# More of the first FFN inside the oscillator recurrence, and no filling matmuls on zeros in it

## The chip, the cores and the metric

The kernel runs on the 8 cores of one Trainium2 chip. Each core takes one of the 8 batch items and never talks to another. The metric is the device time in microseconds of the slowest core; lower is better.

## The reference, cut to what matters

```python
def _rk4_step(q, p, drive, coupling, bias):       # one step: four derivative evaluations
    dq1, dp1 = _derivative(q, p, drive, coupling, bias)
    ...
    q_next = q + DT / 6.0 * (dq1 + 2 * dq2 + 2 * dq3 + dq4)
    ...
def _derivative(q, p, drive, coupling, bias):
    i_couple = jnp.tanh(q) @ coupling.T           # 512 x 512
    dq = q - q ** 3 / 3.0 - p + drive + i_couple + bias
    dp = EPSILON * (q + ALPHA - BETA * p)
    return (dq, dp)
def _L0_ffn_ref(x, W1, W2, W3):                   # hidden size 2048
    hidden = jax.nn.silu(jnp.einsum('bsd,hd->bsh', x, W1)) * jnp.einsum('bsd,hd->bsh', x, W3)
    hidden = fwht(hidden)                         # Walsh-Hadamard transform
    return jnp.einsum('bsh,dh->bsd', hidden, W2)
...
x = x + _L0_ffn_ref(_L0_cond_ref(cond, cond, x, coupling, bias), W1, W2, W3)   # recurrence over the 256 rows of x, then FFN 1
x = x + _L1_ffn_ref(_L1_cond_ref(x, ...), ...)    # 16-head attention, then 8 experts, 2 per token
```

Per core: 256 dependent Runge-Kutta steps on a state of 512 numbers, an FFN on the 256 resulting rows, attention, and an FFN of experts.

## The kernel before

The 512 state values lie as 128 partitions x 4. `oscillator` runs all 256 steps as straight code, each engine with its own program, tied by counting semaphores. There is no planner: each engine's order is the order in which its code is written.

A step t has four stages s = 0 to 3. In each, TensorE multiplies the coupling matrix with the change of tanh since the step's main value (`Tl`, L419 and L178, 16 tiles), VectorE (DVE) hands it the cubic term's change in two halves (`phi`, L428, multiplied by a scaled identity at L183), and ScalarE (ACT) takes tanh and square of the sum. VectorE then writes the next stage's start into PSUM (the "seed", L435, and L544 for stage 0). GpSimd (POOL) does the linear part: `leak` (L569, L570) forms W from M and ND; L579 to L584 form the rows R that L432 needs in stage 1; L586 and L587 write the finished row into `X`, the FFN's input; L589 to L594 prepare stage 3 and the next step.

The coupling with the main value (`main_ps`, L211, 32 tiles of 64 columns) for the next step is cut by `MAIN` over stages 0 to 2: 8, 12 and 12 tiles. In the last stage VectorE adds the drive of the next step to it (ND, L537), clips M (L539), forms `late` (L541) and seeds (L544).

What is left of each engine's time within a step is used for the FFN behind it. One slot on VectorE per stage, `spare(t, s)`, lies between the R rows and the seed; it holds one 128x128 operation: a fold of the Walsh-Hadamard transform into the down weights (`butterfly`, L385, 256 of them on RD, all SBUF; one in stage 1 of steps 4 to 129, then also in stage 2), the low half of the fp16 split of the up weights (L398, stage 2 of steps 2 to 129), or a piece of the FFN for the first 128 tokens, whose 16 hidden chunks start from step 130 on, 7 steps apart (`gate_at`). TensorE has one slot behind each stage. What of it is not used there is filled by `warm_up` (L218): matmuls on zeros, 256 columns behind stage 0 of every step and 384 + 256 behind stage 3.

`ffn` then does the rest: for each of 16 chunks, gate and up projections of the last 128 tokens (24 matmuls of 128 columns), the split of the down weights (L698 on ScalarE, L731 on VectorE), the 128-wide Hadamard factor, and the down projection of all 256 tokens (6 matmuls of 512 columns). Meanwhile GpSimd prepares weights for the attention (`prepare`, L1285 to L1301).

## Time and profile before

| | |
|---|---|
| median of 3 runs (lowest, highest) | 1314.87 us (1309.78, 1318.65) |
| profiled execution, its own time | 1315.94 us |
| its span, slowest core (core 5) | 1314.2 us; the other cores 1291.7 to 1311.2 us |
| recurrence, core 5 | about 14 to 1052.6 us |
| first FFN block, core 5 | 1052.6 to 1103 us |
| attention and experts, core 5 | 1103 to 1314.2 us |

The cores differ by up to 22 us, in the part behind the recurrence; the metric takes the slowest. All rows below are of core 5, except where a group names core 1.

### The profile page before, as it was taken

How to read it: one execution, taken by the hardware profiler on the slowest of the kernel's cores; microseconds unless marked ns; L12 is line 12 of the kernel's file. 1: busy time of each engine (PE TensorE's matmuls, PEld its weight loads, DVE VectorE, ACT ScalarE, POOL GpSimd, SP SyncE). 2: the span in 40 equal slices, each digit the busy share in tenths (PEclk: the TensorE clock that was granted, in tenths of full speed). 3: DMA queues.
4: the chain of work that ended last, by engine and by line, in shares of the span. 5: the costliest groups of instructions: out<-in, count | busy, mean ns of one | idle time of the engine just before them, and what ended most of it. 6: DMA issues, size and time to landing. Idle time of an engine off the chain costs nothing. (4 is left out here: it accounts for less than half of the span.)

```text
span 1314.2 us, 81327 instructions; the slowest of 8 cores (1291.7 to 1314.2 us)
## 1 busy us (share of the span) xinstructions
PE 1246.0 (95%) x30053; PEld 1049.0 (80%) x30053; DVE 1194.7 (91%) x12180; ACT 574.6 (44%) x4566; POOL 547.9 (42%) x2618
## 2 busy tenths in 40 slices
PE   8999999999999989999999999999999988699898
PEld 6788888888888878888888888888888864456665
DVE  6999999999999989999999999999999974687775
ACT  4444444444444434444444444444444343577542
POOL 2445555555555445554455554555544440011100
PEclk9999999999999999999999999999999999765688
DMA  3310000000000020000000000000000001940000
GB/s 103 99 54 21 21 20 21 21 21 21 21 21 21 20 71 5 5 4 5 5 5 4 5 5 5 4 5 5 5 5 4 5 3 44 295 174 2 1 1 17
DMA packets 13024, 38.52 MB, mean 29 GB/s; under 512 B 3664, under 2 KB 8528, under 8 KB 11856
## 3 DMA queue, kind: packets, MB, share of 16 engines
q1 hardware_dynamic: 12624, 33.32, 8.4%
q8 instruction: 235, 3.85, 1.2%
q14 instruction: 165, 1.35, 0.3%
HBM read 30.70 MB, written 2.62 MB: 25 GB/s over the span
## 5 line engine op out<-in xcount | busy, mean ns | idle before, releaser
L178 PE MATMUL osc_state<-osc_Tl,osc_CW 128*128 128x48 f16 x16384 | 618.0, 184 | 26.4 <-issue 5.5
L178 PEld LDWEIGHTS osc_state<-osc_Tl,osc_CW 128*128 128x128 f16 x16384 | 507.9, 96 | 132.2 <-DVE osc_Tl L419 91.8
L295 ACT ACTIVATE osc_T<-osc_state 128x2 f32<-128x2 f32 x2046 | 329.4, 172 | 603.3 <-PE osc_state L183 603.3
L211 PE MATMUL osc_main<-osc_Th,osc_CW 128*128 128x64 f16 x8192 | 376.7, 192 | 3.8 <-DVE osc_CW L345 3.0
L183 PE MATMUL osc_state<-osc_phi,osc_ID 128*128 128x2 f16 x2048 | 332.2, 172 | 2.8 <-DVE osc_phi L428 1.8
L298 ACT ACTIVATE osc_square<-osc_state 128x2 f32<-128x2 f32 x2046 | 324.6, 167 | 0.0
L419 DVE TENSOR_TENSOR osc_Tl<-osc_T,osc_Th 128x2 f16<-128x2 f32 x2048 | 310.4, 157 | 8.3 <-ACT osc_T L295 7.8
L211 PEld LDWEIGHTS osc_main<-osc_Th,osc_CW 128*128 128x128 f16 x8192 | 313.6, 97 | 4.5 <-DVE osc_CW L345 3.5
L424 DVE SCALAR_TENSOR_TENSOR osc_cube<-osc_square,osc_state 128x2 f32<-128x2 f32 x1536 | 226.3, 149 | 0.0
L183 PEld LDWEIGHTS osc_state<-osc_phi,osc_ID 128*128 128x128 f16 x2048 | 195.8, 96 | 14.3 <-DVE osc_phi L428 4.0
L589 POOL TENSOR_TENSOR osc_before<-osc_cube,osc_R 128x4 f32<-128x4 f32 x256 | 59.4, 232 | 330.8 <-DVE osc_R L432 330.8
L432 DVE SCALAR_TENSOR_TENSOR osc_R<-osc_state,osc_R 128x4 f32<-128x4 f32 x1536 | 184.6, 152 | 1.0 <-issue 0.6
L428 DVE TENSOR_TENSOR osc_phi<-osc_cube 128x2 f16<-128x2 f32 x1024 | 151.4, 153 | 0.9 <-DVE osc_cube L424 0.6
L218 PE MATMUL osc_warm<-osc_zero 128*128 128x256 f16 (+2 forms) x601 | 145.8, 292 | 0.0
L183 PE MATMUL osc_state<-osc_diff,osc_ID 128*128 128x2 f16 x512 | 87.3, 171 | 0.0
L435 DVE SCALAR_TENSOR_TENSOR osc_state<-osc_cube,osc_R 128x4 f32<-128x4 f32 x512 | 83.3, 163 | 2.2
L428 DVE TENSOR_TENSOR osc_phi<-osc_cubic,osc_base 128x2 f16<-128x2 f32 x512 | 83.9, 167 | 0.0
L594 POOL TENSOR_TENSOR osc_base<-osc_cube,osc_line 128x4 f32<-128x4 f32 x255 | 51.4, 202 | 77.6 <-DVE osc_cube L424 77.6
L428 DVE TENSOR_TENSOR osc_phi<-osc_cube,osc_before 128x2 f16<-128x2 f32 x512 | 76.2, 154 | 1.0 <-issue 1.0
L455 DVE SCALAR_TENSOR_TENSOR osc_diff<-osc_q,osc_line 128x2 f16<-128x2 f32 x512 | 75.8, 148 | 0.0
L450 DVE SCALAR_TENSOR_TENSOR osc_cubic<-osc_square,osc_q 128x2 f32<-128x2 f32 x510 | 73.4, 147 | 0.1
L444 DVE TENSOR_SCALAR osc_q<-osc_state 128x2 f32<-128x2 f32 x510 | 72.5, 146 | 0.4 <-ACT osc_square L298 0.2
(174 smaller groups left out, 1958.8 us busy)
## 6 DMA issues: line engine op xcount, KB each, us to landing
stage<-w_up SPq DMA_DIRECT2D x16, 512.0 KB, 4.2
RU<-moe_up SPq DMA_DIRECT2D x4, 2048.0 KB, 23.1
RD<-moe_down SPq DMA_DIRECT2D x1, 4096.0 KB, 42.7
RD<-w_down SPq DMA_DIRECT2D x1, 3584.0 KB, 15.8
qk<-qkv_qkp SPq DMA_DIRECT2D x16, 128.0 KB, 2.4
osc_coupS<-coup SPq DMA_DIRECT2D x1, 1024.0 KB, 5.9
wst<-w_qkv SPq DMA_DIRECT2D x1, 768.0 KB, 8.6
osc_Dr<-drive SPq DMA_DIRECT2D x1, 512.0 KB, 6.8
```

Of the source, the lines that this page charges most:

```text
L178: return pe.matmul(state[:, 2 * par + m // 2, o:o + WARM], CW[:, 0, k, m * P:(m + 1) * P], Tl[:, par, k:k + 1].to_broadcast([P, WARM]), st ...
L183: return pe.matmul(bank_half(par, h), ID[:], changes[:, half[h]], start=False, stop=False, skip_group_check=True)
L211: ins = pe.matmul(main_ps[:, m * LANE:m * LANE + 64], CW[:, wp, k, m * P:(m + 1) * P], Th[:, t % 2, k:k + 1].to_broadcast([P, 64]), start= ...
L218: return pe.matmul(warm[:, 0:columns], zero[:, 0:P], zero[:, 0:columns], start=True, stop=True)
L295: act.activation(T[:, 1 + t % 2 if s == 0 else 0, half[h]], source(h), ACT.Tanh, scale=unit).then_inc(tanh_ready, 1)
L298: act.activation(square[:, half[h]], source(h), ACT.Square, scale=(FINE * unit ** 3 / 3) ** 0.5).then_inc(square_ready, 1)
L419: dve.tensor_tensor(Tl[:, s % 2, half[h]], T[:, 1 + t % 2 if s == 0 else 0, half[h]], Th[:, t % 2, half[h]], ALU.subtract).then_inc(delta_ ...
L424: return dve.scalar_tensor_tensor(cube[:, s % 2, half[h]], square[:, half[h]], -linear * UNIT[s - 1], bank_half(1 - s % 2, h), ALU.add, AL ...
L428: dve.tensor_tensor(phi[:, half[h]], now[:, half[h]], then[:, half[h]], ALU.subtract).then_inc(phi_ready, 1)
L432: return dve.scalar_tensor_tensor(halves(out), bank(1 - s % 2), factor * UNIT[s - 1], halves(row), ALU.mult, ALU.add)
L435: dve.scalar_tensor_tensor(bank(1 - s % 2), halves(now), -IDW, halves(rest), ALU.mult, ALU.add).then_inc(seed_ready, 1)
L455: dve.scalar_tensor_tensor(diff[:, half[h]], now_q[:, half[h]], -(DIFF + FINE) * UNIT[3], line[:, half[h]], ALU.mult, ALU.add).then_inc(di ...
```

## The change

- `warm_up` is called only before the first step; the fills on zeros within the steps are gone.
- `MAIN` is now 6, 14 and 12 tiles. Behind the third group two matmuls of 4 columns add the drive of the next step (`DrS`, an fp16 split of the drive made once before the loop). VectorE's last stage reads `main_ps` directly for `late`; ND becomes a copy behind the seed, for GpSimd alone, with a semaphore of its own (`nd_ready`).
- GpSimd's first operation of a step waits for the second `phi` of stage 0 instead of for q.
- A new slot `spare(t, 0)`, between `part` and the seed of stage 0. Butterflies go into the slots of stages 0 and 1 (steps 4 to 131) instead of stage 1 alone.
- The FFN chunks of the first 128 tokens go every 4 steps; the split of the down weights (steps 132 to 196) and the down projection of these 128 tokens (from step 138) move into the steps. From step 203 on, the gate and up projections and the Hadamard factor of 64 more tokens, a chunk every 3 steps.
- `ffn` has 64 tokens to project, no weight split, and the down projection of 128 tokens (3 matmuls of 512 columns per chunk).
- The coupling matrix and the drive are loaded into columns of RD that are not yet in use, in pieces of 512 and 256 bytes. The first load of `w_down` is 8 of 32 groups instead of 4.

```diff
-MAIN = (0, 8, 20, 32)
+MAIN = (0, 6, 20, 32)
...
-GATE_FIRST, GATE_EVERY = 130, 7
+GATE_FIRST, GATE_EVERY = 130, 4
+LATER = 192
+LATER_FIRST, LATER_EVERY = 203, 3
+SPLIT_FIRST = 133
+DOWN_FIRST = 138
...
                 if last == len(tiles):
+                    if t == 1:
+                        pe.wait_ge(drive_split, 2)
+                    if t:
+                        for part in range(2):
+                            ins = pe.matmul(main_sums, ID[:], DrS[:, part, t], start=False, stop=(part == 1),
+                                            skip_group_check=True)
                     ins.then_inc(main_ready, 1)
...
+            def down_early(c, first, last):
+
+                products = [(cols, hp, wp) for cols in range(2) for hp, wp in ((0, 0), (0, 1), (1, 0))]
+                if first == 0:
+                    pe.wait_ge(wd_lo, 4 * (c + 1))
+                    pe.wait_ge(mix_ok, c + 1)
+                for i in range(first, last):
+                    cols, hp, wp = products[i]
+                    pe.matmul(acc0[:, cols * 256:cols * 256 + 256], mix0[:, c, hp, :], WD[:, c, wp, cols * 256:cols * 256 + 256],
+                              start=(c == 0 and i == 0), stop=(c == HC - 1 and i == 5), skip_group_check=True)
...
                     if s == 0:
-                        warm_up(256)
+                        fill_first(t)
...
-                    elif s < 3:
-                        warm_up(384)
-                    elif t < LAST:
...
-                        if not filled:
-                            warm_up(384)
-                            warm_up(256)
+                    elif s == 3 and t < LAST:
+                        fill_last(t)
...
+                act.activation(WD[:, c, 0, cols], RD[:, c, cols], ACT.Copy, scale=WS).then_inc(wd_hi, 1)
...
-                elif (s == 1 or t >= GATE_FIRST) and t >= 4 and own.level < BUTTERFLY * GROUPS:
+                elif s < 2 and t >= 4 and own.level < BUTTERFLY * GROUPS:
                     butterfly()
...
+                spare(t, 0)
                 own.wait(n)
                 seed(0, cubic[:], part[:])
...
                 dve.wait_ge(main_ready, t + 2)
-                n_nd = own.mark(dve.tensor_tensor(ND[:], main_sums, Dr[:, t + 1], ALU.add))
+                n = own.mark(dve.scalar_tensor_tensor(late[:], cube[:, 1], -IDW, main_sums, ALU.mult, ALU.add))
                 own.wait(n_m)
                 dve.tensor_scalar(M[:], Mu[:], CS * (SHIFT + CLAMP), CS * (SHIFT - CLAMP), ALU.min, ALU.max).then_inc(m_ready, 1)
-                own.wait(n_nd)
-                n = own.mark(dve.scalar_tensor_tensor(late[:], cube[:, 1], -IDW, ND[:], ALU.mult, ALU.add))
                 own.wait(n)
                 dve.wait_ge(m_ready, t + 2)
                 dve.tensor_tensor(bank(0), halves(late[:]), halves(M[:]), ALU.add).then_inc(seed_ready, 1)
+                dve.tensor_copy(ND[:], main_sums).then_inc(nd_ready, 1)
...
-                pool.wait_ge(q_ready, t + 1)
+                pool.wait_ge(phi_ready, 2 * STAGES * t + 2)
...
             def down(c):
-                pe.wait_ge(down_lo, c + 1)
                 pe.wait_ge(mix_lo, c + 1)
-                for tt, hidden in enumerate((mix0[:, c], mix[:, c % 2])):
-                    for n, (hp, wp) in enumerate(((0, 0), (0, 1), (1, 0))):
-                        last = pe.matmul(acc_ps[tt][:, :], hidden[:, hp, :], WD[:, c, wp, :],
-                                         start=(c == 0 and n == 0), stop=(c == HC - 1 and n == 2), skip_group_check=True)
+                for n, (hp, wp) in enumerate(((0, 0), (0, 1), (1, 0))):
+                    last = pe.matmul(acc1[:, :], mixL[:, c, hp, :], WD[:, c, wp, :],
+                                     start=(c == 0 and n == 0), stop=(c == HC - 1 and n == 2), skip_group_check=True)
...
-            def down_low(c):
-                dve.wait_ge(down_hi, c + 1)
-                dve.scalar_tensor_tensor(WD[:, c, 1], RD[:, c], WS, WD[:, c, 0], ALU.mult, ALU.subtract).then_inc(down_lo, 1)
-
```

VectorE, last stage of a step into stage 0 of the next, in the kernel before:

```order
L428 TENSOR_TENSOR osc_phi<-osc_cube,osc_before 128x2 [waits osc_cube_ready]
L537 TENSOR_TENSOR osc_ND<-osc_main,osc_Dr 128x4 [waits osc_main_ready]
L539 TENSOR_SCALAR osc_M<-osc_Mu 128x4 [waits osc_dve_own]
L541 SCALAR_TENSOR_TENSOR osc_late<-osc_cube,osc_ND 128x4 [waits osc_dve_own]
L544 TENSOR_TENSOR osc_state<-osc_late,osc_M 128x2x2 [waits osc_m_ready,osc_dve_own]
L419 TENSOR_TENSOR osc_Tl<-osc_T,osc_Th 128x2 [waits osc_tanh_ready]
```

The same place in the changed kernel:

```order
L557 TENSOR_TENSOR osc_phi<-osc_cube,osc_before 128x2 [waits osc_cube_ready]
L667 SCALAR_TENSOR_TENSOR osc_late<-osc_cube,osc_main 128x4 [waits osc_main_ready]
L669 TENSOR_SCALAR osc_M<-osc_Mu 128x4 [waits osc_dve_own]
L672 TENSOR_TENSOR osc_state<-osc_late,osc_M 128x2x2 [waits osc_m_ready,osc_dve_own]
L673 COPY osc_ND<-osc_main 128x4
L548 TENSOR_TENSOR osc_Tl<-osc_T,osc_Th 128x2 [waits osc_tanh_ready]
```

One operation has moved from ahead of the seed (L544, now L672) to behind it.

VectorE, end of stage 0 into stage 1 of one step before (`osc_R` is the row that GpSimd prepares):

```order
L428 TENSOR_TENSOR osc_phi<-osc_cubic,osc_base 128x2 [waits osc_cubic_ready]
L475 SCALAR_TENSOR_TENSOR osc_Th<-osc_T 128x4
L478 SCALAR_TENSOR_TENSOR osc_part<-osc_q,osc_W 128x4 [waits osc_w_ready]
L435 SCALAR_TENSOR_TENSOR osc_state<-osc_cubic,osc_part 128x2x2 [waits osc_dve_own]
L419 TENSOR_TENSOR osc_Tl<-osc_T,osc_Th 128x2 [waits osc_tanh_ready]
L424 SCALAR_TENSOR_TENSOR osc_cube<-osc_square,osc_state 128x2 [waits osc_square_ready]
L419 TENSOR_TENSOR osc_Tl<-osc_T,osc_Th 128x2 [waits osc_tanh_ready]
L424 SCALAR_TENSOR_TENSOR osc_cube<-osc_square,osc_state 128x2 [waits osc_square_ready]
L428 TENSOR_TENSOR osc_phi<-osc_cube 128x2 [waits osc_now_ready,osc_dve_own]
L432 SCALAR_TENSOR_TENSOR osc_R<-osc_state,osc_R 128x4 [waits osc_r_ready]
```

The same place in the changed kernel, in a step with butterflies:

```order
L557 TENSOR_TENSOR osc_phi<-osc_cubic,osc_base 128x2 [waits osc_cubic_ready]
L604 SCALAR_TENSOR_TENSOR osc_Th<-osc_T 128x4
L607 SCALAR_TENSOR_TENSOR osc_part<-osc_q,osc_W 128x4 [waits osc_w_ready]
L478 TENSOR_TENSOR RD<-osc_level 128x8x16 [waits osc_level_own]
L564 SCALAR_TENSOR_TENSOR osc_state<-osc_cubic,osc_part 128x2x2 [waits osc_dve_own]
L548 TENSOR_TENSOR osc_Tl<-osc_T,osc_Th 128x2 [waits osc_tanh_ready]
L553 SCALAR_TENSOR_TENSOR osc_cube<-osc_square,osc_state 128x2 [waits osc_square_ready]
L548 TENSOR_TENSOR osc_Tl<-osc_T,osc_Th 128x2 [waits osc_tanh_ready]
L553 SCALAR_TENSOR_TENSOR osc_cube<-osc_square,osc_state 128x2 [waits osc_square_ready]
L557 TENSOR_TENSOR osc_phi<-osc_cube 128x2 [waits osc_now_ready,osc_dve_own]
L561 SCALAR_TENSOR_TENSOR osc_R<-osc_state,osc_R 128x4 [waits osc_r_ready]
```

A butterfly (now L478) stands between `part` and the seed of stage 0; the rest is in its old order.

GpSimd, start of a step before:

```order
L569 TENSOR_TENSOR osc_W<-osc_M,osc_of_m 128x16 [waits osc_m_ready]
L570 TENSOR_TENSOR osc_W<-osc_W,osc_ND 128x12 [waits osc_pool_own]
L579 TENSOR_TENSOR osc_R<-osc_q,osc_of_q 128x24 [waits osc_q_ready]
L582 TENSOR_TENSOR osc_cube<-osc_cubic,osc_R 128x4 [waits osc_cubic_ready,osc_pool_own]
L584 TENSOR_TENSOR osc_R<-osc_R,osc_W 128x12 [waits osc_w_ready]
```

And in the changed kernel:

```order
L698 TENSOR_TENSOR osc_W<-osc_M,osc_of_m 128x16 [waits osc_m_ready]
L700 TENSOR_TENSOR osc_W<-osc_W,osc_ND 128x12 [waits osc_nd_ready,osc_pool_own]
L708 TENSOR_TENSOR osc_R<-osc_q,osc_of_q 128x24 [waits osc_phi_ready]
L711 TENSOR_TENSOR osc_cube<-osc_cubic,osc_R 128x4 [waits osc_cubic_ready,osc_pool_own]
L713 TENSOR_TENSOR osc_R<-osc_R,osc_W 128x12 [waits osc_w_ready]
```

The order is the same; two waits are later ones.

## Rows read from the trace of the kernel before

**Rows 1.** Windows of core 5: recurrence, first FFN, attention

```profile
core 5: us, PE busy (x) PEld busy (x) DVE busy (x) ACT busy (x) POOL busy (x), PEclk, DMA share, GB/s
300.00:400.00 100.00, 98.34 (x2725) 85.74 (x2725) 98.06 (x1151) 43.48 (x425) 50.99 (x250) 1.00 0.07 20
1052.57:1103.05 50.48, 45.00 (x512) 32.54 (x512) 32.31 (x82) 19.62 (x65) 15.77 (x10) 1.00 0.01 3
1140.00:1160.00 20.00, 16.96 (x205) 11.47 (x202) 19.95 (x56) 17.02 (x31) 3.46 (x12) 1.00 1.02 346
```

**Rows 2.** Timeline of VectorE over one step: start, duration (us), line, output<-inputs

```profile
161.78 0.15 DVE L537 TENSOR_TENSOR osc_ND<-osc_main,osc_Dr 128x4 f32<-128x4 f32 x1
161.85 0.17 DVE L539 TENSOR_SCALAR osc_M<-osc_Mu 128x4 f32<-128x4 f32 x1
161.97 0.16 DVE L541 SCALAR_TENSOR_TENSOR osc_late<-osc_cube,osc_ND 128x4 f32<-128x4 f32 x1
162.16 0.17 DVE L544 TENSOR_TENSOR osc_state<-osc_late,osc_M 128x4 f32<-128x4 f32 x1
162.25 0.15 DVE L419 TENSOR_TENSOR osc_Tl<-osc_T,osc_Th 128x2 f16<-128x2 f32 x1
...
162.74 0.19 DVE L428 TENSOR_TENSOR osc_phi<-osc_cubic,osc_base 128x2 f16<-128x2 f32 x1
...
162.92 0.15 DVE L428 TENSOR_TENSOR osc_phi<-osc_cubic,osc_base 128x2 f16<-128x2 f32 x1
...
163.06 0.15 DVE L478 SCALAR_TENSOR_TENSOR osc_part<-osc_q,osc_W 128x4 f32<-128x4 f32 x1
...
163.76 0.15 DVE L432 SCALAR_TENSOR_TENSOR osc_R<-osc_state,osc_R 128x4 f32<-128x4 f32 x1
...
164.04 0.28 DVE L385 TENSOR_TENSOR osc_level<-RD 128x128 f32<-128x128 f32 x1
...
164.97 0.28 DVE L398 SCALAR_TENSOR_TENSOR WU<-stage,WU 128x128 f16<-128x128 f32 x1
```

**Rows 3.** Timeline of GpSimd over the same step

```profile
162.10 0.21 POOL L569 TENSOR_TENSOR osc_W<-osc_M,osc_of_m 128x16 f32<-128x16 f32 x1
...
162.68 0.23 POOL L579 TENSOR_TENSOR osc_R<-osc_q,osc_of_q 128x24 f32<-128x24 f32 x1
...
163.16 0.21 POOL L584 TENSOR_TENSOR osc_R<-osc_R,osc_W 128x12 f32<-128x12 f32 x1
...
165.06 0.25 POOL L589 TENSOR_TENSOR osc_before<-osc_cube,osc_R 128x4 f32<-128x4 f32 x1 [1.25 <-DVE osc_R L432]
```

**Rows 4.** GpSimd's L589, 100 to 500 us: count, min/median/max ns, first and last start

```profile
L589 POOL TENSOR_TENSOR osc_before<-osc_cube,osc_R x99: 244/245/247, 100.9 to 499.7; 128x4 f32<-128x4 f32 x99
```

**Rows 5.** The same line, 910 to 1045 us, where the last slots are empty

```profile
L589 POOL TENSOR_TENSOR osc_before<-osc_cube,osc_R x34: 198/198/246, 909.9 to 1042.6; 128x4 f32<-128x4 f32 x34
```

**Rows 6.** Timeline of TensorE over the same step: 12 main tiles

```profile
164.09 0.53 PE L211 MATMUL osc_main<-osc_Th,osc_CW 128*128 128x64 f16 x12
```

**Rows 7.** Core 1, window of low clock, columns as in rows 1

```profile
71.40:74.70 3.30, 3.30 (x76) 3.01 (x73) 2.56 (x28) 1.51 (x13) 1.05 (x5) 0.54 0.03 7
```

**Rows 8.** Core 1, TensorE timeline there, the same matmul of two following stages

```profile
72.42 0.18 PE L183 MATMUL osc_state<-osc_phi,osc_ID 128*128 128x2 f16 x1
...
73.78 0.19 PE L183 MATMUL osc_state<-osc_phi,osc_ID 128*128 128x2 f16 x1
```

**Rows 9.** Timeline of the setup

```profile
8.59 2.29 DVE L345 SCALAR_TENSOR_TENSOR osc_CW<-osc_coupS,osc_CW 128x2048 f16<-128x2048 f32 x1 [0.65 <-ACT osc_CW L277]
```

**Rows 10.** Timeline of the first FFN block

```profile
1062.74 3.34 POOL L1293 TENSOR_TENSOR wsp<-wst,wsp 128x1536 f16<-128x1536 f32 x1
...
1068.22 0.83 PE L647 MATMUL ffn_gate<-X,WU 128*128 128x128 f16 x12
...
1100.19 0.81 PE L664 MATMUL ffn_acc<-ffn_WD,mix 128*128 128x512 f16 x3
1100.84 0.81 PE L664 MATMUL ffn_acc<-ffn_WD,ffn_mix 128*128 128x512 f16 x3
```

More of the change, by code:

```diff
@@ L75, in wait, with oscillator @@
         self.eng.wait_ge(self.sem, n)
[L78 removed]
+def oscillator(nc, drive, cond, bias, coup, ident, X, prefetch, RD, in_down, stage, in_up, WU, wu_lo, had, mix0, mixL, WD, acc0):
     with ExitStack() as ctx:
@@ L212, in couple_main @@
                                     Th[:, t % 2, k:k + 1].to_broadcast([P, 64]), start=(n == 0),
-                                    stop=(n == len(tiles) - 1), skip_group_check=True)
+                                    stop=(t == 0 and n == len(tiles) - 1), skip_group_check=True)
                 if last == len(tiles):
-                    ins.then_inc(main_ready, 1)
-            def warm_up(columns):
-                return pe.matmul(warm[:, 0:columns], zero[:, 0:P], zero[:, 0:columns], start=True, stop=True)
@@ L220, in project_early @@
-            def project_early(hc, n):
-                which, third = n // 3, n % 3
-                products = [(wp, xp, k) for wp, xp in ((0, 0), (1, 0), (0, 1)) for k in range(DC)]
-                for n in range(DC * third, DC * third + DC):
-                    wp, xp, k = products[n]
-                    last = pe.matmul(gu_ps[:, which * EARLY:(which + 1) * EARLY], WU[:, hc, which, wp, k * P:(k + 1) * P],
-                                     X[:, xp, k, 0:EARLY], start=(n == 0), stop=(n == 3 * DC - 1), skip_group_check=True)
-                if which and third == 2:
-                    last.then_inc(gu_done, 1)
@@ new lines, in couple_main, with warm_up, project_early @@
+                    ins.then_inc(main_ready, 1)
+            def warm_up(columns, t=0):
+                return pe.matmul(acc0[:, 0:columns], zero[:, 0:P], zero[:, 0:columns], start=(t <= DOWN_FIRST),
+                                 stop=True, skip_group_check=True)
+            def project_early(n, first, last):
+                w = tokens(n)
+                products = [(which, wp, xp, k) for which in range(2) for wp, xp in ((0, 0), (1, 0), (0, 1)) for k in range(DC)]
+                for i in range(first, last):
+                    which, wp, xp, k = products[i]
+                    ins = pe.matmul(gu_ps[:, which * w:(which + 1) * w], WU[:, n % HC, which, wp, k * P:(k + 1) * P],
+                                    X[:, xp, k, 0:EARLY] if n < HC else X[:, xp, k, EARLY:LATER],
+                                    start=(i % (3 * DC) == 0), stop=(i % (3 * DC) == 3 * DC - 1), skip_group_check=True)
+                if last == len(products):
+                    ins.then_inc(gu_done, 1)
@@ new lines, in transform_early @@
+            def transform_early(n):
+                w = tokens(n)
+                pe.wait_ge(hid_ready, n + 1)
+                pe.matmul(had_ps[:, 0:w], HAD[:], hid[:, 0, 0:w], start=True, stop=False)
+                pe.matmul(had_ps[:, 0:w], HAD[:], hid[:, 1, 0:w], start=False, stop=True).then_inc(had_done, 1)
+            def down_early(c, first, last):
[3 more added lines that the diff above has]
+                    pe.wait_ge(mix_ok, c + 1)
+                for i in range(first, last):
+                    cols, hp, wp = products[i]
+                    pe.matmul(acc0[:, cols * 256:cols * 256 + 256], mix0[:, c, hp, :], WD[:, c, wp, cols * 256:cols * 256 + 256],
+                              start=(c == 0 and i == 0), stop=(c == HC - 1 and i == 5), skip_group_check=True)
@@ L332, in _ @@
+                if n_end is not None and n_end >= HC and at_end == 0:
+                    hidden_high(n_end)
+                if n_end is not None and at_end == 1:
+                    mixed_high(n_end)
                 stage_of(t, 1)
+                if n is not None and n < HC and at == 3:
+                    gate_tanh(n)
+                if n_end is not None and n_end < HC and at_end == 0:
+                    hidden_high(n_end)
                 stage_of(t, 2)
+                split_down_high(t)
@@ L377, in butterfly @@
                     dve.wait_ge(in_down, 16)
-                if group == 4 and lev == 0 and not minus:
+                if group == FIRST_GROUPS and lev == 0 and not minus:
                     dve.wait_ge(in_down, 32)
@@ L383, in butterfly @@
                 if k:
-                    own.wait(own.butterfly)
-                own.butterfly = own.mark(dve.tensor_tensor(
-                    dst.rearrange("p (i x) n -> p i x n", x=2)[:, :, minus], src[:, 0:HC // 2], src[:, HC // 2:HC],
-                    ALU.subtract if minus else ALU.add))
+                    dve.wait_ge(level_own, k)
+                dve.tensor_tensor(dst.rearrange("p (i x) n -> p i x n", x=2)[:, :, minus], src[:, 0:HC // 2], src[:, HC // 2:HC],
+                                  ALU.subtract if minus else ALU.add).then_inc(level_own, 1)
@@ L747, in _ @@
                     mixed_low(i - 3)
-            dve.wait_ge(in_res, 16)
             dve.wait_ge(down_done, HC)
-            for tt in range(CT):
-                dve.scalar_tensor_tensor(x1[:, tt], acc_ps[tt][:, :], 1 / WS, xres[:, tt], ALU.mult, ALU.add).then_inc(x1_ok, 1)
+            residual(1, acc1)
         @block.gpsimd
```

257 lines of the change are left out of this document (164 added, 93 removed).

## The prediction

> **What bounds the kernel now.** I read the windows first, by stretch [rows 1]. In the recurrence TensorE and VectorE are both busy 98% of the time and GpSimd half of it, which does not yet say who sets the time: part of TensorE's work there is fill on zeros. The timeline of one step does. VectorE works through the step with a start every 0.07 us and pauses in few places: before `late` it waits for ND, before the seed at 162.16 for `late`, and in stage 1 the row R at 163.76 needs GpSimd's rows [rows 2, 3]. The step is one loop through TensorE, ScalarE and VectorE; a delay on VectorE between the last seed and the next seed is paid 256 times over. The first FFN block takes 50.48 us, of which TensorE is busy 45.00 at clock 1.00 [rows 1]: it is bound by TensorE, so work taken out of it comes off the time. Attention and experts are the same code before and after.
>
> **The last stage and the filler: no loss, some slack.** `late` can start where ND started, 161.78 in place of 161.97. The seed then waits for M instead, which ends at 161.85 + 0.17 = 162.02; with the 0.03 that VectorE takes from an end to the start that waits for it (`late` ends 162.13, seed 162.16) the seed starts at 162.05, 0.11 earlier [rows 2]. The copy of ND now stands behind it and takes one start, 0.07 to 0.08, so `Tl`, 162.25 before, starts at 162.21: 0.04 earlier. The first `phi` of stage 0 lasts 0.19 where its twin lasts 0.15, because GpSimd's L579 began 0.06 ahead of it; with L579 moved behind `phi` that 0.04 goes too [rows 2, 3]. The second `phi` starts at about 162.84, 0.08 earlier than 162.92. On TensorE, the slot behind stage 1 now holds 14 main tiles where 12 were busy 0.53 from 164.09 [rows 6]. Two more, at about 0.03 each, put its end at 164.68; the first `Tl` of the next stage is sent at about 164.40 (0.08 behind the seed at 164.32) and its tiles queue behind that slot already now, but the tile that ends the stage waits for the second `phi`, some 0.4 later. I cost it at nothing; without any cover it would be 2 × 0.03 × 256 = 15 us. The fills lay behind the matmuls that are waited for and ahead of ones whose input is later still; taking them out gains nothing.
>
> **GpSimd's rows are late next.** L579 now starts after the second `phi`: that ends at 162.84 + 0.15 = 162.99, and GpSimd starts 0.08 after an end on VectorE (M ends 162.02, L569 starts 162.10), so 163.07. From its start to the end of L584 is 163.16 + 0.21 − 162.68 = 0.69, so the rows are there at 163.76, and R in stage 1 starts at 163.79. Before it started at 163.76 [rows 2, 3]. So the whole 0.08 is given back and 0.02 to 0.03 more, say 0.025. If the slot of stage 1 holds a 128x128 operation, which takes 0.20 of issue (L385 164.04, seed behind it), this passes on to the seed; without one there is slack of about that size. The price is 0.025 us per step in steps with a filled slot: 64 steps of the down split (133 to 196) give 1.6 us. With empty slots: nothing.
>
> **The butterfly in stage 0.** Its slot is behind `part`. `part` starts 0.14 behind the second `phi` and the slot 0.07 behind that: 162.84 + 0.21 = 163.05. GpSimd's L579 wants to start at 163.07. The rows show what happens when a GpSimd operation starts behind a 128x128 VectorE operation with two SBUF inputs: L589 lasts 245 ns where L398 began 0.09 ahead of it (164.97 and 165.06), in 99 steps of 99, and 198 ns in the last steps, whose slots are empty [rows 2 to 5]. It is held until 0.09 + 0.047 = 0.136 us after VectorE's start. In the new place GpSimd comes only 0.01 to 0.02 later than VectorE, so it is held for 0.12. L579 to L584 is a chain, so the rows come 0.12 later, and R, the `phi` behind it and the slot of stage 1, again filled, with it: 0.025 + 0.12 = 0.145 us per step. The 256 butterflies go in pairs into steps 4 to 131: 128 × 0.145 = 18.6 us. The bounds: 0.025 × 128 = 3.2 us if GpSimd is not held, 18.6 if it is. I take the upper one, because L589 is held in every one of those steps.
> The Trainium skill, page "SBUF — State Buffer", section "Who interferes with whom", says that a VectorE instruction with two SBUF inputs contends with a GpSimd instruction that reads SBUF, and its summary that the second to issue fully blocks until the first finishes, so the blocked one should be the one off the critical path. By that rule the hold would last all of the butterfly's 0.28, 0.26 for GpSimd, another 0.14 × 128 = 18 us, about 1334; the 47 ns of rows 4 and 5 agree with a hold, but with one that ends after 0.136. Either way it speaks against a butterfly just ahead of L579.
>
> **The other work moved into the steps.** Down projections of 2 × 256 columns in slot 0 and 4 × 256 in slot 3 take the place of fills of 256 and 384 + 256 columns, up to 1024 columns against 640 in slot 3 of every fourth step. 512 columns take 0.216 us (1100.19 to 1100.84 is three) [rows 10], so 4 × 256 take 0.43, which is about what fits from one stage's last `phi` to the next `Tl`. Their ScalarE and VectorE parts stand in slots that were used before or are free. Zero, with 0 to 4 us for misfits.
>
> **Setup.** The drive's split adds one ScalarE copy and one VectorE operation of 1024 columns each ahead of the first seed; 2048 columns took 2.29 us [rows 9], so about 1.2 each. With the loads in short pieces, up to 1 us more, I take 2.9 us (2 to 4).
>
> **The FFN block.** Per chunk TensorE loses 3 × 512 columns, 0.65 us, and 26 matmuls go from 128 to 64 columns. Twelve of 128 are busy 0.83, twelve of 64 0.53 [rows 6, 10]: 0.025 each, 0.65 for 26. So 1.30 per chunk, 20.8 us for 16. The weight split that VectorE waits for at the start and one of two final residual operations go as well, about 1.2. Gain 22.0 us; the block ends at about 28.5. It could be 16 only, if the waits on GpSimd's long operations (3.34 us, [rows 10]) weigh as before on shorter chunks, and 24 if they go.
>
> **Sum**, against the profiled execution's own 1315.94 (its span 1314.2 and what lies around it): + 18.6 + 1.6 + 2.9 − 22.0 = 1317.0. It lies 1.1 above the median of the runs shown, so the forecast is **1316 us**. A measurement of this kernel tells no change apart to about 1%, 13 us.
>
> **Rivals.** (a) GpSimd is not held, because so small a distance goes the other way or not at all: only 0.025 in these 128 steps, 1316 − 15.4 = 1301. For it: the distance is about that of the rows' rounding, and no row shows a hold at so small a one. Against: L589 is held in all 99 steps, to 244 to 247 ns [rows 4]. (b) L579 gets ahead of the butterfly and holds that: L579 held `phi` until 0.10 after its own start (162.68, `phi` ends 0.04 late) [rows 2, 3]; the butterfly then starts about 0.1 late, most of it covered by the wait for the seed's tanh, 0.044 per step in all as an estimate: 5.6 instead of 18.6, so 1303. (c) The slower side: without fills TensorE's clock falls to 1.2 GHz in the recurrence. On core 1 the window at 71.4 has the granted clock at 0.54, and there the same matmul of two following stages is 1.36 us apart, against 0.93 from L385 to L398 at full clock [rows 2, 7, 8]: 4 × 0.43 = 1.7 us per step. It decides only if the clock stays low; in steps 4 to 131 alone that is +220 us, about 1500, and a few spells of some tens of steps would give 1340 to 1400. Against it: the attention at 1140 holds 1.00 with TensorE busy 16.96 of 20 and weight loads 11.47, while the recurrence has 85.74 of 100 of weight loads without the fills' help; only about 0.7 us of each 4 us step of TensorE's busy time goes [rows 1]. (d) The change does less than it says in the FFN block: 16 instead of 22, with up to 4 us of misfits, 1326 to 1330. (e) The hold lasts as long as the butterfly is busy, 0.26 instead of 0.12: 1334; rows 4 and 5 speak against it.
>
> **How the numbers follow.** Forecast 0.50, (a) 0.16, (b) 0.14, (d) 0.08, (c) 0.06, (e) 0.02, anything else 0.04, half on each side. The range takes in the forecast, (a), (b) and (d): 1297 to 1329. Faster by over 1% (below 1301.7) is about the lower half of (a), a part of (b), and a part of the forecast whose hold is smaller: 0.24. Slower by over 1% (above 1328) is (c), (e), a part of (d) and of the rest: 0.12. Within 1%: 0.64.
>
> **What would show it.** After: the seed of a step 0.11 earlier against M; L708 behind a butterfly longer than 0.23 by 0.12 in steps 4 to 131 and not after; the step 4.13 us there, 4.01 in steps 133 to 196, 3.98 in the last ones; granted clock 1.00; the first FFN block 28 to 30 us. The prediction is wrong if L708 is not stretched or the step with two butterflies is under 4.05, if the clock shows 0.5 for long stretches, or if the FFN block is far from 28.

## The result: slower by 2.8%, outside the range

| | before | changed |
|---|---|---|
| median of 4 runs (lowest, highest) | 1312.32 us (1309.52, 1318.65) | 1348.77 us (1343.98, 1351.44) |
| profiled execution, its own time | 1315.94 us | 1347.34 us |
| span of its slowest core | 1314.2 us (core 5) | 1345.6 us (core 0) |

The ratio is 1.0276, 95% interval 1.0199 to 1.0352: slower, though the interval just leaves open whether by 2%. The forecast was 1316 us, the range ended at 1329.

The windows of the changed kernel, core 0: two steps with butterflies, two later steps without, and the first FFN block (columns as in rows 1):

```profile
274.92:283.49 8.57, 7.45 (x220) 6.78 (x217) 8.16 (x96) 3.49 (x34) 4.42 (x20) 1.00 0.02 5
865.34:873.64 8.30, 7.82 (x226) 7.17 (x223) 7.88 (x89) 3.08 (x32) 3.91 (x20) 1.00 0.01 2
1112.14:1139.39 27.25, 24.68 (x464) 18.34 (x464) 15.90 (x66) 8.73 (x49) 14.17 (x10) 0.94 0.02 5
```

A step takes 4.29 us with two butterflies and 4.15 without, where the kernel before has 3.99 at both places. TensorE's clock is granted in full in both windows. The FFN block takes 27.25 us, where it took 50.48 [rows 1]. So the gain came as expected, and a loss in the steps more than ate it. The steps repeat so exactly that most of the study reads one number from each trace: the median step, of all 8 cores, in steps 215 to 250 ("quiet") and in steps 16 to 100 ("with butterflies").

Where in the step, from the timeline of VectorE of the changed kernel, a quiet step of core 0, with the lines that answer to rows 2:

```profile
865.26 0.14 DVE L557 TENSOR_TENSOR osc_phi<-osc_cubic,osc_base 128x2 f16<-128x2 f32 x1
865.34 0.15 DVE L604 SCALAR_TENSOR_TENSOR osc_Th<-osc_T 128x4 f16<-128x4 f32 x1
...
866.09 0.21 DVE L557 TENSOR_TENSOR osc_phi<-osc_cube 128x2 f16<-128x2 f32 x1
866.22 0.15 DVE L561 SCALAR_TENSOR_TENSOR osc_R<-osc_state,osc_R 128x4 f32<-128x4 f32 x1
...
868.22 0.15 DVE L667 SCALAR_TENSOR_TENSOR osc_late<-osc_cube,osc_main 128x4 f32<-128x4 f32 x1
868.29 0.17 DVE L669 TENSOR_SCALAR osc_M<-osc_Mu 128x4 f32<-128x4 f32 x1
868.57 0.21 DVE L672 TENSOR_TENSOR osc_state<-osc_late,osc_M 128x4 f32<-128x4 f32 x1
868.70 0.15 DVE L673 COPY osc_ND<-osc_main 128x4 f32<-128x4 f32 x1
868.77 0.14 DVE L548 TENSOR_TENSOR osc_Tl<-osc_T,osc_Th 128x2 f16<-128x2 f32 x1
...
869.49 0.15 DVE L604 SCALAR_TENSOR_TENSOR osc_Th<-osc_T 128x4 f16<-128x4 f32 x1
```

And GpSimd's, the same step, with the lines that answer to rows 3:

```profile
865.49 0.23 POOL L708 TENSOR_TENSOR osc_R<-osc_q,osc_of_q 128x24 f32<-128x24 f32 x1 [0.45 <-DVE osc_phi L557]
865.79 0.20 POOL L711 TENSOR_TENSOR osc_cube<-osc_cubic,osc_R 128x4 f32<-128x4 f32 x1
865.94 0.21 POOL L713 TENSOR_TENSOR osc_R<-osc_R,osc_W 128x12 f32<-128x12 f32 x1
866.10 0.20 POOL L715 CAST X<-osc_R 128x4 f16<-128x4 f32 x1
...
868.54 0.22 POOL L698 TENSOR_TENSOR osc_W<-osc_M,osc_of_m 128x16 f32<-128x16 f32 x1
868.99 0.21 POOL L700 TENSOR_TENSOR osc_W<-osc_W,osc_ND 128x12 f32<-128x12 f32 x1 [0.23 <-DVE osc_ND L673]
```

Two places pay for it, 0.08 and 0.12; from `Tl` to the second `phi` 0.02 come back (0.65 instead of 0.67), and from R to the read of the main sums nothing changes (2.00 both times). Together that is the 0.167 by which the step grew, within rounding.

- **The last stage.** From the start of the operation that reads the main sums to `Tl` it was 162.25 − 161.78 = 0.47 [rows 2]; it is 868.77 − 868.22 = 0.55. M ends at 868.46; the seed starts at 868.57, 0.11 later, not 0.03. By then GpSimd's L698 (868.54) has begun; the seed lasts 0.21 instead of 0.17 and the next start follows after 0.13.
- **Stage 1.** From the second `phi` of stage 0 to R it was 163.76 − 162.92 = 0.84 [rows 2]; it is 866.22 − 865.26 = 0.96. GpSimd's L711 ends at 865.99, the `phi` that needs it starts at 866.09, again 0.10 later, and is drawn out to 0.21. GpSimd's L715 starts 0.01 behind it and is the likely reason: with the waits in the other order (below) the two are 0.02 apart, and `phi` lasts 0.16.

In a step with butterflies, the two engines at the start of the step, then GpSimd's L708 over 95 such steps and over 115 quiet ones:

```profile
275.06 0.28 DVE L478 TENSOR_TENSOR RD<-osc_level 128x128 f32<-128x128 f32 x1
...
275.94 0.16 DVE L561 SCALAR_TENSOR_TENSOR osc_R<-osc_state,osc_R 128x4 f32<-128x4 f32 x1
```

```profile
275.07 0.38 POOL L708 TENSOR_TENSOR osc_R<-osc_q,osc_of_q 128x24 f32<-128x24 f32 x1 [0.45 <-DVE osc_phi L557]
```

```profile
L708 POOL TENSOR_TENSOR osc_R<-osc_q,osc_of_q x95: 352/384/388, 93.2 to 500.0; 128x24 f32<-128x24 f32 x95
```

```profile
L708 POOL TENSOR_TENSOR osc_R<-osc_q,osc_of_q x115: 225/225/227, 623.0 to 1099.9; 128x24 f32<-128x24 f32 x115
```

L708 starts just behind the butterfly and is held for 384 − 225 ns = 0.16 us; the step is 4.292 − 4.150 = 0.142 longer. This is the mechanism of the forecast, which gave 0.12.

### The profile page after: what moved, and what is told of

It reads as the page before. It is cut to its first block and busy times, and to the rows that moved or that the text cites. A ratio compares the mean times of both kernels' runs of the same rounds, so it can differ in the third digit from the quotient of the medians.

```text
span 1345.6 us, 82586 instructions; the slowest of 8 cores (1323.7 to 1345.6 us)
## 1 busy us (share of the span) xinstructions
PE 1206.6 (90%) x30450; PEld 1052.9 (78%) x30450; DVE 1212.0 (90%) x12293; ACT 585.6 (44%) x4663; POOL 561.2 (42%) x2618
## 5 line engine op out<-in xcount | busy, mean ns | idle before, releaser
L204 PE MATMUL osc_state<-osc_Tl,osc_CW 128*128 128x48 f16 x16384 | 647.3, 184 | 101.5 <-DVE osc_Tl L548 78.4
L204 PEld LDWEIGHTS osc_state<-osc_Tl,osc_CW 128*128 128x128 f16 x16384 | 518.5, 96 | 155.2 <-DVE osc_Tl L548 152.0
L548 DVE TENSOR_TENSOR osc_Tl<-osc_T,osc_Th 128x2 f16<-128x2 f32 x2048 | 307.1, 155 | 5.2 <-ACT osc_T L358 4.5
L237 PEld LDWEIGHTS osc_main<-osc_Th,osc_CW 128*128 128x128 f16 x8192 | 302.4, 98 | 4.8 <-DVE osc_CW L435 4.4
L557 DVE TENSOR_TENSOR osc_phi<-osc_cube 128x2 f16<-128x2 f32 x1024 | 158.9, 158 | 13.8 <-POOL osc_cube L711 0.5
L708 POOL TENSOR_TENSOR osc_R<-osc_q,osc_of_q 128x24 f32<-128x24 f32 x256 | 77.9, 304 | 116.2 <-DVE osc_phi L557 116.2
L700 POOL TENSOR_TENSOR osc_W<-osc_W,osc_ND 128x12 f32<-128x12 f32 x256 | 53.3, 208 | 64.6 <-DVE osc_ND L673 60.4
L672 DVE TENSOR_TENSOR osc_state<-osc_late,osc_M 128x4 f32<-128x4 f32 x255 | 54.5, 214 | 27.3 <-DVE osc_M L669 1.1
L579 DVE SCALAR_TENSOR_TENSOR osc_cubic<-osc_square,osc_q 128x2 f32<-128x2 f32 x510 | 78.9, 158 | 0.1
```

The lines of the kernel that those rows point to most:

```text
L204: return pe.matmul(state[:, 2 * par + m // 2, o:o + WARM], CW[:, 0, k, m * P:(m + 1) * P], Tl[:, par, k:k + 1].to_broadcast([P, WARM]), st ...
L237: ins = pe.matmul(main_ps[:, m * LANE:m * LANE + 64], CW[:, wp, k, m * P:(m + 1) * P], Th[:, t % 2, k:k + 1].to_broadcast([P, 64]), start= ...
L548: dve.tensor_tensor(Tl[:, s % 2, half[h]], T[:, 1 + t % 2 if s == 0 else 0, half[h]], Th[:, t % 2, half[h]], ALU.subtract).then_inc(delta_ ...
L557: dve.tensor_tensor(phi[:, half[h]], now[:, half[h]], then[:, half[h]], ALU.subtract).then_inc(phi_ready, 1)
L579: ins = dve.scalar_tensor_tensor(cubic[:, half[h]], square[:, half[h]], SMAX, now_q[:, half[h]], ALU.min, ALU.mult)
L708: n = own.mark(pool.tensor_tensor(row, q[:, t % 2].unsqueeze(1).to_broadcast([P, 6, DC]), of_q[:], ALU.mult))
```

## The experiments

The theory after the result (A): the last stage and stage 1 are late because of waits on VectorE and of GpSimd's later start; the butterfly holds L708. Within it (A1): where an instruction has two waits, it matters which is met last. "Second" below is the wait that is written second; the list of the program's order prints it first. The rivals: order is nothing and the pair costs 0.10 anyway (A2), all of the loss sits at the seed (B), and the missing fills slow TensorE (C).

### GpSimd's first operation back at q

```diff
-                pool.wait_ge(phi_ready, 2 * STAGES * t + 2)
+                pool.wait_ge(q_ready, t + 1)
```

> The changed kernel, with one line back: GpSimd's first operation of a step waits for q again, not for the second phi of stage 0. In the changed kernel a step takes 4.150 us where no butterfly is in it and 4.292 where two are, against 3.983 before. Theory A (the rows come late: GpSimd's chain of L708, L711, L713 sets the first phi and R of stage 1, and the butterfly in stage 0 holds its first link): both costs of stage 1 go, 0.11 in every step and 0.14 more in the steps with butterflies, and about 0.02 to 0.04 comes back because L708 again holds the first phi of stage 0; steps of 4.05 to 4.09 everywhere, total 1305 to 1315. Theory B (all of the loss sits in the last stage, at the seed behind M): steps stay at 4.15 and 4.29. Theory C (the missing fills slow TensorE): steps stay at 4.15 and 4.29.

Measured: 4.080 quiet, 4.086 with butterflies, 1324.26 us. The steps are as expected, and B is out; the total is 9 us above the top of what was expected. The cost of the butterflies is gone (0.006 left), and stage 1 is back in time; the last stage is as late as in the changed kernel. A step without butterflies gained 0.07, not 0.11, since L708 (842.92) now draws out the first `phi` again, to 0.18, as in rows 2, and L700 (842.71) `cubic` too. VectorE's timeline of this run:

```profile
842.76 0.17 DVE L579 SCALAR_TENSOR_TENSOR osc_cubic<-osc_square,osc_q 128x2 f32<-128x2 f32 x1
...
843.00 0.18 DVE L557 TENSOR_TENSOR osc_phi<-osc_cubic,osc_base 128x2 f16<-128x2 f32 x1
```

The hold itself is not gone. In a step with butterflies the one of stage 0 now starts 0.02 ahead of GpSimd's L713, and L713 is held instead of L708, for 0.33 − 0.21 = 0.12 us. There it costs nearly nothing, as the rows are early:

```profile
277.97 0.28 DVE L478 TENSOR_TENSOR osc_level<-osc_level 128x128 f32<-128x128 f32 x1
```

```profile
277.99 0.33 POOL L713 TENSOR_TENSOR osc_R<-osc_R,osc_W 128x12 f32<-128x12 f32 x1
```

### The two waits in the other order

```diff
-                own.wait(n)
                 dve.wait_ge(m_ready, t + 2)
+                own.wait(n)
                 dve.tensor_tensor(bank(0), halves(late[:]), halves(M[:]), ALU.add).then_inc(seed_ready, 1)
...
-                own.wait(n[0])
                 dve.wait_ge(now_ready, t + 1)
+                own.wait(n[0])
                 change(cube[:, 1], cube[:, 0], 0)
```

> The changed kernel, with the two waits ahead of one instruction in the other order, at two places on VectorE: the seed of stage 0 (M's semaphore first, then the engine's own) and the first phi of stage 1 (GpSimd's semaphore first, then the own). Both start 104 ns after the end of the operation that comes last, where instructions with one wait start 34 ns after it. Theory A1 (which of two waits is met last matters, because one of them is a step of its own in the engine's queue): the two places each gain about 0.07, and the seed, now ahead of GpSimd's L698, is no longer held by it, 0.05 more; steps of 4.00 to 4.05 without butterflies. Theory A2 (the order does not matter; two waits, or this pair of engines, cost 104 whichever comes last): no change, 4.15 and 4.29.

Measured: 4.004 quiet, 4.180 with butterflies, 1317.02 us. Nothing but the order of two waits in two places was changed, and 0.15 of the lost 0.167 came back. VectorE's timeline of this run:

```profile
845.12 0.17 DVE L669 TENSOR_SCALAR osc_M<-osc_Mu 128x4 f32<-128x4 f32 x1
845.33 0.17 DVE L672 TENSOR_TENSOR osc_state<-osc_late,osc_M 128x4 f32<-128x4 f32 x1
845.41 0.16 DVE L673 COPY osc_ND<-osc_main 128x4 f32<-128x4 f32 x1
845.48 0.15 DVE L548 TENSOR_TENSOR osc_Tl<-osc_T,osc_Th 128x2 f16<-128x2 f32 x1
```

The seed starts 0.04 behind M's end (845.29) and, now ahead of L698 (845.37), lasts 0.17. A1 stands, A2 is out.

### The seed's order alone

```diff
-                own.wait(n)
                 dve.wait_ge(m_ready, t + 2)
+                own.wait(n)
```

> The changed kernel with only the seed's two waits in the other order. The run with both places swapped took 4.004 us per step without butterflies and 4.180 with them, 0.15 and 0.11 less than the changed kernel. Theory A1 splits the 0.15: at the seed 0.07 for the wait and 0.047 because the seed is then ahead of GpSimd's L698 and not held by it, less what GpSimd's chain gives back at stage 1; at the first phi of stage 1 the rest. Expected here: the seed 34 ns after M's end, steps of 4.03 to 4.06 without butterflies, 4.16 to 4.20 with them. If the gain was all at the phi, 4.15.

Measured: 4.040 quiet, 4.178 with butterflies, 1319.01 us (2 runs). The seed is worth 0.11 of the 0.15; the first `phi` of stage 1 the other 0.036 in quiet steps and nothing with butterflies, where R waits for the held rows anyway.

### M ahead of late

```diff
-                n = own.mark(dve.scalar_tensor_tensor(late[:], cube[:, 1], -IDW, main_sums, ALU.mult, ALU.add))
                 own.wait(n_m)
                 dve.tensor_scalar(M[:], Mu[:], ...).then_inc(m_ready, 1)
+                dve.wait_ge(main_ready, t + 2)
+                n = own.mark(dve.scalar_tensor_tensor(late[:], cube[:, 1], -IDW, main_sums, ALU.mult, ALU.add))
```

> The changed kernel, with M ahead of late in the last stage, so that late, not M, ends last. Theory: the seed starts 34 ns after late ends, in all 0.09 to 0.14 earlier than in the changed kernel, since M's late semaphore and the hold by GpSimd's L698 both go; steps of 4.01 to 4.06 without butterflies and 4.15 to 4.20 with them. If the seed's 104 ns is a hold by another engine's access to the same data or bank and not by the waits, it stays where it is: 4.15 and 4.29.

Measured: 4.151 quiet, 4.291 with butterflies, 1344.89 us: a miss. The timeline of VectorE:

```profile
863.92 0.19 DVE L667 TENSOR_SCALAR osc_M<-osc_Mu 128x4 f32<-128x4 f32 x1
864.02 0.14 DVE L669 SCALAR_TENSOR_TENSOR osc_late<-osc_cube,osc_main 128x4 f32<-128x4 f32 x1
864.22 0.21 DVE L672 TENSOR_TENSOR osc_state<-osc_late,osc_M 128x4 f32<-128x4 f32 x1
```

M has its own wait (for Mu), which I had not counted; it starts 0.10 ahead of `late` instead of 0.07 and ends at 864.11. `late` ends at 864.16, the later of the two, and still the seed starts at 864.22, 0.11 behind M. The steps are those that were expected if the 0.10 came from another engine's access and not from the waits. The two runs before rule that out, since they moved nothing but waits. What fits all three is that the second wait delays by 0.10 from its own moment even if the first is met after it: the start is the later of first wait met + 0.03 (864.19 here) and second wait met + 0.10 (864.21).

### The fills back, and the kernel before without them

```diff
-                return pe.matmul(acc0[:, 0:columns], zero[:, 0:P], zero[:, 0:columns], start=(t <= DOWN_FIRST),
+                return pe.matmul(acc0[:, 0:columns], zero[:, 0:P], zero[:, 0:columns], start=(t < DOWN_FIRST),
...
+                else:
+                    warm_up(256, t)
...
+                else:
+                    warm_up(384, t)
+                    warm_up(256, t)
```

> The changed kernel with the fills on zeros back in every slot of TensorE that is empty behind stage 0 and stage 3, 256 and 384 + 256 columns, into the accumulator of the down projection, to which they add zeros. Theory A (GpSimd and the waits): steps stay at 4.15 and 4.29, total within 5 us of the changed kernel's 1349. Theory C (TensorE answers faster when it was kept busy just before): steps go back towards 3.98 to 4.05, total 1300 to 1315.

Measured: 4.150 quiet, 4.292 with butterflies, 1335.06 us. The steps are those of the changed kernel, within 4 ns; C is out. The time is 14 us below the median, where 5 were expected at most. The difference lies behind the FFN block (184 to 193 us by core, 185 to 207 in the changed kernel's profile), and one run doesn't tie it to the fills.

The other way round, the kernel before without fills:

```diff
-                    if s == 0:
-                        warm_up(256)
...
-                    elif s < 3:
-                        warm_up(384)
...
-                        if not filled:
-                            warm_up(384)
-                            warm_up(256)
```

> The kernel before without the fills on zeros inside the steps, nothing else. Theory: the fills cover nothing and cost nothing: steps stay at 3.98, total 1305 to 1318. Rival: without the fills TensorE's granted clock falls after one of the stalls at 65 or 485 us and stays low, where stages take 1.36 us instead of 0.92: over 1400.

Measured: 3.987 quiet, 3.988 with butterflies, 1311.36 us. In the steps the fills are free to keep and free to drop. Behind the last step they are not quite: without them the granted clock falls on some cores at the start of the FFN block (0.50 from 1112 to 1118 us on core 5 of the changed kernel). The block takes 50.4 to 54.3 us by core here, against 50.4 to 50.6 before; and in the changed kernel 27.2 to 30.1, against 27.2 to 28.7 with the fills back. The fills don't prevent it everywhere: with them back, core 2 still shows 0.52 for the first 6 us of the block and takes 28.6, the other seven 27.2 to 27.3. The windows of that block on core 5, in the changed kernel and with the fills back:

```profile
1111.57:1141.63 30.06, 26.70 (x464) 19.87 (x464) 16.10 (x66) 8.58 (x49) 14.17 (x10) 0.85 0.02 5
```

```profile
1112.85:1140.13 27.28, 23.34 (x464) 16.90 (x464) 16.68 (x66) 8.58 (x49) 14.21 (x10) 1.00 0.02 5
```

### Early rows and all three orders

```diff
-                pool.wait_ge(phi_ready, 2 * STAGES * t + 2)
+                pool.wait_ge(q_ready, t + 1)
...
-                own.wait(own.mark(pool.tensor_tensor(W[:], M[:].unsqueeze(1)..., of_m[:], ALU.mult)))
+                n = own.mark(pool.tensor_tensor(W[:], M[:].unsqueeze(1)..., of_m[:], ALU.mult))
                 pool.wait_ge(nd_ready, t + 1)
+                own.wait(n)
```

with the two swaps on VectorE from above.

> The changed kernel with GpSimd's first operation back at q, and the waits in the other order at the seed, at the first phi of stage 1 and at GpSimd's L700 (ND's semaphore was the second one there, and L700 starts 144 ns after ND's end, against 80 with one wait). Theory A: both losses are gone and the 0.046 that the earlier seed brings stays, with butterflies or without: steps of 3.93 to 3.99 throughout, total 1275 to 1295, faster than before. Rival: the first phi of stage 0 is again held by L708 and the butterfly now holds L711 or L713 on the path: 4.00 to 4.10 in butterfly steps, total 1295 to 1310.

Measured: 4.038 quiet, 4.081 with butterflies, 1307.57 us (11 runs, 1297.36 to 1326.27), ratio to before 0.9962 (0.9923 to 1.0000). The step missed: 4.04, not 3.93 to 3.99. One reason is in VectorE's timeline:

```profile
833.69 0.15 DVE L553 SCALAR_TENSOR_TENSOR osc_cube<-osc_square,osc_state 128x2 f32<-128x2 f32 x1
...
833.94 0.16 DVE L557 TENSOR_TENSOR osc_phi<-osc_cube 128x2 f16<-128x2 f32 x1
```

With early rows it is the own operation (`cube`, ends 833.84) that comes last, and the swap has put it second: `phi` starts 0.10 behind it. So the rule works against the swap here: the wait for an engine's own operation costs 0.10 too where it is the second one. The next run takes back this one swap.

> GpSimd's first operation back at q, and the waits in the other order at the seed and at GpSimd's L700 only; the first phi of stage 1 keeps its old order, since with early rows the own operation (cube) is what it waits for last, and in the run that swapped it too it started 104 ns after that, 0.045 later than before. Theory A1: 4.037 minus 0.045, 3.98 to 4.00 without butterflies, total 1275 to 1305. If the swap there cost nothing, 4.04.

Measured: 3.991 quiet, 3.998 with butterflies, 1295.68 us. The 0.045 are back. What the earlier seed brings is still lost: GpSimd's L701 and L709 begin among `cubic` and `phi` and draw both out, to 0.18 and 0.19, as in the first experiment.

### GpSimd's first operation behind the first phi

```diff
-                pool.wait_ge(phi_ready, 2 * STAGES * t + 2)
+                pool.wait_ge(phi_ready, 2 * STAGES * t + 1)
```

with the swaps at the seed and at L700.

> As the last one, but GpSimd's first operation waits for the first phi of stage 0 and not for q. It then starts about 0.02 after Th: too late to hold the phis of stage 0 (they last 186 ns and not 148 when it starts among them), 0.13 ahead of the butterfly and not behind it, and early enough for R in stage 1. Theory: neither hold nor late rows, and the earlier seed's gain stays: 3.92 to 3.95 without butterflies, up to 0.03 more with them, total 1265 to 1292. Rival: L708 now holds part, and the butterfly L711: 3.98 to 4.05 with butterflies.

Measured: 3.954 quiet, 3.979 with butterflies, 1290.59 us (6 runs, 1287.49 to 1291.99), ratio to before 0.9841 (0.9800 to 0.9881). The steps are as expected, the quiet ones at the upper end of 3.92 to 3.95. The timeline of VectorE, with GpSimd's L709 at 817.37:

```profile
817.29 0.15 DVE L557 TENSOR_TENSOR osc_phi<-osc_cubic,osc_base 128x2 f16<-128x2 f32 x1
817.36 0.15 DVE L604 SCALAR_TENSOR_TENSOR osc_Th<-osc_T 128x4 f16<-128x4 f32 x1
...
818.06 0.16 DVE L557 TENSOR_TENSOR osc_phi<-osc_cube 128x2 f16<-128x2 f32 x1
818.13 0.15 DVE L561 SCALAR_TENSOR_TENSOR osc_R<-osc_state,osc_R 128x4 f32<-128x4 f32 x1
```

R starts 0.84 behind the second `phi`, as before the change [rows 2], and both `phi` of stage 0 last 0.15.

### ND on ScalarE

Ahead of `late` (with the early rows and the two VectorE swaps of the first combined run, but not the swap at L700), and behind the seed (with the swaps and the wait of the last run):

```diff
-                dve.tensor_copy(ND[:], main_sums).then_inc(nd_ready, 1)
...
                 stage_of(t, 3)
+                if t < LAST:
+                    act.wait_ge(main_ready, t + 2)
+                    act.activation(ND[:], main_sums, ACT.Copy).then_inc(nd_ready, 1)
...
-                dve.wait_ge(main_ready, t + 2)
+                dve.wait_ge(nd_ready, t + 2)
```

> As the run with GpSimd early and the waits in the other order, and ND is copied by ScalarE behind its stage 3, where it is idle, so that nothing stands on VectorE between the seed and Tl; late waits for that copy instead of for TensorE. Theory: VectorE's queue is what sets stage 0 (ten starts of 0.07 from seed to the second phi), so 0.07 less per step: 3.86 to 3.92, total 1257 to 1280. Rival: ScalarE's copy ends after late could start, or stage 0 then waits for tanh: 3.93 to 4.00, as without it.

Measured: 4.034 quiet, 4.078 with butterflies, 1307.37 us (10 runs), ratio 0.9951 (0.9919 to 0.9982). Nothing is gained over the 4.038 of the combined run, which is the rival's mechanism (its 3.93 to 4.00 had assumed a faster start): the copy ends at 833.27 and `late` starts at 833.30, so `late` waits for it.

```diff
                 stage_of(t, 0)
+                if t:
+                    act.wait_ge(seed_ready, STAGES * t + 1)
+                    act.activation(ND[:], main_sums, ACT.Copy).then_inc(nd_ready, 1)
...
+                    if t:
+                        dve.wait_ge(nd_ready, t + 1)
...
-                dve.tensor_copy(ND[:], main_sums).then_inc(nd_ready, 1)
```

> As the one that waits for the first phi, and ND is copied by ScalarE behind its tanh and square of stage 0, after the seed, instead of by VectorE between seed and Tl. In the earlier run with ND on ScalarE the copy stood ahead of late and held it 0.07 back, so nothing was won. Theory: VectorE's queue of ten starts from the seed to the second phi loses one, 0.07 per step: 3.85 to 3.88, total 1247 to 1275. Rival: Tl then waits for tanh, and the gain is 0.03 or less.

Measured: 3.950 quiet, 3.975 with butterflies, 1280.65 us (6 runs, 1272.39 to 1286.56), ratio to before 0.9770 (0.9726 to 0.9814). In the step the rival holds: 0.004 was gained, not 0.07. ScalarE's and VectorE's timelines there:

```profile
810.46 0.17 ACT L358 ACTIVATE osc_T<-osc_state 128x2 f32<-128x2 f32 x1
...
810.58 0.18 ACT L413 ACTIVATE osc_ND<-osc_main 128x4 f32<-128x4 f32 x1
```

```profile
810.37 0.17 DVE L677 TENSOR_TENSOR osc_state<-osc_late,osc_M 128x4 f32<-128x4 f32 x1
810.51 0.16 DVE L551 TENSOR_TENSOR osc_Tl<-osc_T,osc_Th 128x2 f16<-128x2 f32 x1
...
810.66 0.16 DVE L551 TENSOR_TENSOR osc_Tl<-osc_T,osc_Th 128x2 f16<-128x2 f32 x1
```

The second `Tl` starts 0.03 behind the end of tanh (810.63). It did so in the run before as well, with the copy still on VectorE:

```profile
820.50 0.17 ACT L358 ACTIVATE osc_T<-osc_state 128x2 f32<-128x2 f32 x1
...
820.70 0.16 DVE L548 TENSOR_TENSOR osc_Tl<-osc_T,osc_Th 128x2 f16<-128x2 f32 x1
```

So tanh, and not VectorE's queue, set that start in both, and the copy had stood in time that, but for some 0.01, nobody waited for. The total is still 10 us lower than the run before it, of which the profiles show some 4 to 5 in the recurrence (first `Th` to the FFN block, 1026 to 1030 us by core against 1031 to 1035: fewer of the irregular pauses between steps); the rest lies behind it and is open. This is the fastest version of the study: it keeps the change and is 2.3% faster than the kernel before (the interval, 1.9 to 2.7%, just leaves open whether by 2%).

## Why the prediction was wrong, step by step

- **The sum, as measured**, in the two profiled executions: 256 × 0.167 = 42.8 us for every step, 128 × 0.142 = 18.2 for the butterflies, the first `Th` 3.0 later (14.60 and 17.58), the FFN block − 23.2, fewer pauses between steps − 4.4 (the recurrence grew by 56.6, from 1038.0 to 1094.6), the part behind the FFN − 4.9: 1315.94 + 31.5 = 1347.4, against its own time of 1347.34. The sum closes because the pauses and the part behind the FFN are what was left over; they are not explained, and the two profiles' slowest cores are different ones. The forecast's terms were 1.6 + 3.2 for all that is not the hold, 15.4 for the hold, 2.9 and − 22.0.
- **The failed step: "the seed starts at 162.05, 0.11 earlier".** It took M's end plus 0.03, a distance read where `late` was the last to come, and used it for M. M's semaphore is the second wait of the seed; behind it the distance is 0.10. The swap at the seed alone gave back 0.11 of 0.167, so this one step is most of the miss. "`Tl` 0.04 earlier" became 0.08 later: 0.07 for the wait, 0.05 because the late seed ran into GpSimd's L698, whose place I had computed and not compared with the seed's.
- **"GpSimd's rows are late next", 0.025 per filled step:** the distance was right, what was set against it was not. The forecast had R start 0.95 behind the second `phi` of stage 0; it was 0.96, where it had been 0.84. Of this 0.11 the forecast paid 0.08 with the earlier seed and the shorter first `phi`, and the rest, in quiet steps, with slack. The seed came late instead, and the first `phi` did get short (0.15), but `cubic` ahead of it was drawn out to 0.17 by L700. So 0.12 is paid in all 256 steps and not 0.025 in 192. That 0.95 and 0.96 are so close is partly luck: L708 to L713 took 0.66 and not 0.69, and I had followed only R and the rows (L713), and not the first `phi` of stage 1, which waits for L711. That wait too is a second one, and had had slack before; its swap was worth 0.036. Behind the first `phi` instead of the second the rows cost nothing.
- **The butterfly's hold:** confirmed, 0.142 against 0.12; L708 stretched by 0.16 in steps with butterflies and by none later; where the hold fell on the early L713 instead, the butterflies cost 0.006 per step. Rivals (a) and (b) are out. The Trainium skill's rule that the one to issue second blocks (page "SBUF — State Buffer", section "Who interferes with whom") agrees in kind with this trace. But the hold ended 0.17 us after the butterfly's start and not with its 0.28; the measurement decides, and (e) is out too.
- **Fills:** right for the steps, and rival (c) is out. Low clock as in [rows 7] came only in short spells, no more than before the change: between 60 and 100 us the mean granted clock was 0.91 to 0.96 by core (0.76 to 1.00 before), later 0.99 to 1.00. Missed: up to 2.8 us at the start of the FFN block on some cores.
- **Setup:** 3.0 against 2.9 in total; its parts were not measured one by one. **FFN block:** 27.2 to 30.1 us by core against 28.5.
- **The other work in the steps:** quiet steps and steps of the down split are equal (4.15 both), so the down projections and splits fit; and from R to the read of the main sums the step takes 2.00 as before, so the two more main tiles fit too. All this was forecast at zero.

With the measured 0.167 in every step in place of its 1.6 + 3.2, the forecast's own arithmetic would have given 1316 + 256 × 0.167 − 4.8 = 1354, within 6 us of the result.

## What to carry to other kernels

A distance from an end to a start holds for one wait, in its place: where a change makes another semaphore the last to arrive, price it as unknown (here 0.03 or 0.10), and write first the wait that is expected to be met last. When a gain is to pay for a loss further on, as the earlier seed for the late rows, say what the loss costs if the gain fails. When a producer is moved later, list all who wait along its chain, not only the last. And where two engines can hold each other, compare the new start times of both in every slot, since here the butterflies cost 0.142 per step where GpSimd's L708 started 0.01 behind them, and 0.025 where it (L709 there) started 0.17 ahead of them.
